# Attention bias added by GpSimd block by block in the QKV stage, and the next block's first one-hots placed ahead of the second residual sum

## The chip, the cores and the metric

The kernel runs on one core of one Trainium2 chip. The metric is the device time of one execution in microseconds (us). The engines are TensorE (PE, its weight loads PEld), VectorE (DVE), ScalarE (ACT), GpSimd (POOL) and SyncE (SP), which only issues transfers.

## The reference, cut to what matters

The input is a graph of 2500 nodes with 256 features and 80000 edges, sorted by destination. One layer of a graph transformer is computed; the last part routes half of the rows through a feed-forward network.

```python
xn = layernorm(x)
# message passing: mean of xn over the sources of each destination
aggr = segment_sum(xn[src], dst) / maximum(counts, 1)[:, None]
gnn = aggr @ W_l.T + xn @ W_r.T + b_r
# linear attention over the whole graph, then a feed-forward network
q, k, v = xn @ Wq + bq, xn @ Wk + bk, xn @ Wv + bv
att = phi(q) @ (phi(k).T @ v) / (phi(q) @ sum(phi(k)))      # per head
x1 = layernorm(xn + att @ Wo + bo) * ln1_g + ln1_b
x2 = layernorm(x1 + relu(x1 @ W1 + b1) @ W2 + b2) * ln2_g + ln2_b
x = x + gnn + x2
# the rows with the highest routing weight go through another network
x = x + routed_ffn(layernorm(x))
```

## The kernel before, in words

The 2500 rows are split into 20 blocks (NT) of 128 rows. The work has three stages: the QKV stage (to about 95 us), the mixing stage (to about 490 us) and the routed network.

**QKV stage.** For step n, VectorE normalises block n of `xn` (L803) and, two steps behind, adds the key bias to the keys in PSUM (L824) and makes the low half of the fp16 copy of `xn` (L826, which counts the semaphore `x16`). Three steps behind it makes `kphi` and `qphi` (L811, L816) from what ScalarE's exponentials (L613, L616) gave. TensorE transposes block n-1 (L1271, counts `xT`), multiplies for keys and values (L1279) and queries (L1287), and accumulates the attention state from `kphi` (L1295). Between these, in steps 1 to 10, VectorE handles the edge lists (L756 to L784, L768 and L774 being additions over 1280 elements). GpSimd makes constants in this stage and then waits until all 20 blocks are counted on `xT` and `x16` (the two waits after L560).

**Mixing stage.** A function `mix` (or `norm_tail` on GpSimd) is written once per engine and called for each step by `steps`: steps 0 to 4 and from 19 on are written out, steps 5 to 18 come from a hardware loop of 7 rounds with two steps each. Several blocks are in flight: in step n the block a = n is aggregated, t1 = n-1 goes through attention and the first norm, t2 = n-2 through the feed-forward network and the second norm, t3 = n-3 through the third.

The aggregation is a product with a 2500 x 128 adjacency matrix, which is made in 8 units per block. For a unit VectorE writes one-hots of sources and keys (`one_hots`, L845: one comparison of 1024 and one of 640 fp16 elements, both inputs in SBUF), TensorE multiplies them (`window`, L1326), and ScalarE copies the result out (L633). After all units TensorE multiplies the adjacency with `xn16` (L1454, L1456).

VectorE's order in a step is written by hand:

1. `heads_and_mean(t1)` (L909 to L920), one-hots 3, `stats3(t3)` (L925 to L927), one-hots 4, `norm3(t3)` (L985 to L991), one-hots 5, 6, 7;
2. `after_attention(t1)`: the first residual sum from PSUM and `xn` with the bias `bo` in it (L934), the graph sum (L938), statistics (L925 to L927);
3. `norm1(t1)`: L944, then L950, which waits for `r1`, the inverse root that GpSimd makes (L542);
4. `after_ff(t2)`: the second residual sum (L957), which waits for TensorE's second feed-forward product (`W2`, L1371) and for `x1b`, then statistics (L959 to L961);
5. one-hots 0 of the next block b = n+1;
6. `norm2(t2)`: L964, then L970, which waits for `r2` (GpSimd, L555) and for `gxb`;
7. one-hots 1 and 2 of the next block.

TensorE's order in a step: transposes of t2 (L1393), windows 0 and 1, first feed-forward product (L1361), transposes of t1 (L1413), windows 2 and 3, products L1421 to L1429, windows 4 and 5, first half of the second feed-forward product (L1371), windows 6 and 7, heads (L1380), second half (L1371, counts `W2`), then the aggregation.

GpSimd's order in a step, in `norm_tail`: `xn` of block n plus `bo`, in place (L532, counts `xnb`, for which L934 of the next step waits); inverse root `r3` (L536) and the addition L538 for t3; inverse root `r1` (L542) and `gxb` (L545) for t1; inverse root `r2` (L555) for t2; `x1b` (L559) for t1. The additions are `tensor_tensor` over 128 x 256 fp32 with both inputs in SBUF.

Of the kernel before, what the change touches and what calls it, by code (L numbers as in the profile page):

```python
# [14 lines left out]
NT = -(-N // P)  # L15
# [71 lines left out]
def after_first(t):  # L87

    return t.j is not None or t.n > 0

def wait(eng, sem, value):

    if not isinstance(value, int) or value > 0:
        eng.wait_ge(sem, value)

def wait_apart(eng, sem, value, met):

    if not isinstance(value, int):
        value = eng.snap(eng.to_reg(value))
    eng.wait_ge(*met)
    eng.wait_ge(sem, value)
# [18 lines left out]
def gps_layer(nc, x, src, dst, w_l, w_r, w_q, w_k, w_v, w_o, w_1, w_2, f_1, f_2, rows, cols, out,  # L123
              xq_d, xg_d, w_d, xb_d):
    f32, f16, i32 = mybir.dt.float32, mybir.dt.float16, mybir.dt.int32
    ALU, ACT = mybir.AluOpType, mybir.ActivationFunctionType
    V, G, A, T = nc.vector, nc.gpsimd, nc.scalar, nc.tensor
    NR = len(ROWS)
    ctx = ExitStack()
    with ctx:  # L130
# [16 lines left out]
        def sem(name):  # L147
            return ctx.enter_context(nc.semaphore(name))
# [3 lines left out]
        xn = xn_m[:, :].rearrange("p (c f) -> p c f", c=NT)  # L152
# [23 lines left out]
        row = {n: rowt[:, i * D:(i + 1) * D] for i, n in enumerate(ROWS)}  # L176
# [143 lines left out]
        s = {n: sem("s_" + n) for n in names}  # L320
# [111 lines left out]
        def _(pool):  # L432
# [68 lines left out]
            assert link.n == link.per, link.n  # L501

            pool.wait_ge(s["flag"], 1)
            fast = pool.value_load(flag[0:1, 0:1], min_val=0, max_val=1)
            with pool.If(fast == 0):
# [8 lines left out]
            def gather_rows(lo, hi):  # L515
                rows_in = xb_d[0:EN, :] if hi <= SURE else xb_d[:, :]
                for c in range(lo, hi):
                    G.indirect_dma_start(gx2[:, c, :], None, rows_in,
                                         bass.IndirectOffsetOnAxis(ap=sid[:, c:c + 1], axis=0)).then_inc(s_gx[c // 2], 16)
# [7 lines left out]

            def norm_tail(st):
                t1, t2, t3 = st.back(1), st.back(2), st.back(3)
                if st.real():  # L530
                    xt = xn[:, bass.ds(st.i, 1), :].rearrange("p a f -> p (a f)")
                    G.tensor_tensor(xt, xt, row["bo"], ALU.add).then_inc(s["xnb"], 1)  # L532
                if t3.real():

                    pool.wait_ge(s["ve3"], t3.done())
                    G.tensor_tensor(rs[:, 2:3], ves[:, 2:3], minus_half[:, 0:1], ALU.pow).then_inc(s["r3"], 1)  # L536
                    wait_apart(pool, s["xn2"], t3.done(), (s["flag"], 1))
                    G.tensor_tensor(xb[:, t3.par, D:2 * D], x2[:, :], xb[:, t3.par, 0:D], ALU.add).then_inc(s["base"], 1)  # L538
                if t1.real():

                    pool.wait_ge(s["ve1"], t1.done())
                    G.tensor_tensor(rs[:, 0:1], ves[:, 0:1], minus_half[:, 0:1], ALU.pow).then_inc(s["r1"], 1)  # L542
                    pool.wait_ge(s["og"], t1.done())
                    wait(pool, s["x2"], t1.back(2).done())
                    G.tensor_tensor(gxb[:, t1.par, :], gx[:, :], cgb[:, :], ALU.add).then_inc(s["gxb"], 1)  # L545
                if st.j is None and st.n == NT + 1:
                    pool.wait_ge(s["sids"], 1)
                    pool.wait_ge(s["agg"], NT)
                    for u in range(2):
                        pool.wait_ge(s_bs[u], 16 * ET1 // 2)  # L550
                    gather_rows(0, 4)
                if t2.real():

                    pool.wait_ge(s["ve2"], t2.done())
                    G.tensor_tensor(rs[:, 1:2], ves[:, 1:2], minus_half[:, 0:1], ALU.pow).then_inc(s["r2"], 1)  # L555
                if t1.real():
                    pool.wait_ge(s["x1"], t1.done())
                    wait(pool, s["y1"], t1.back(1).done())
                    G.tensor_tensor(x1b[:, :], x1[:, t1.par, :], row["b2"], ALU.add).then_inc(s["x1b"], 1)  # L559
            pool.wait_ge(s["const"], NCONST)  # L560
            pool.wait_ge(s["xT"], NT)
            pool.wait_ge(s["x16"], NT)
            steps(pool, NT + 3, norm_tail)

# [154 lines left out]
        def _(dve):  # L720
# [115 lines left out]
            def one_hots(a, w):  # L836

                if w == 0:
                    dve.wait_ge(s["blkc"], a.done())
                if w >= OH or a.j is not None or a.n > 0:  # L840
                    dve.wait_ge(s["win"], a.i * UPB + w + 1 - OH)
                for c, (oh, n) in enumerate(((oh_s, P), (oh_k, KEYS))):
                    of_unit = blk[:, a.par, c, w * TPU * DUP:(w + 1) * TPU * DUP].rearrange("p (e r) -> p e r", r=DUP)
                    grid = [P, TPU, n // DUP, DUP]
                    i = V.tensor_tensor(oh[:, w % OH, :, :].rearrange("p e (m r) -> p e m r", r=DUP),  # L845
                                        iota_n[:, 0:n].rearrange("p (m r) -> p m r", r=DUP).unsqueeze(1).broadcast_to(grid),
                                        of_unit.unsqueeze(2).broadcast_to(grid), ALU.is_equal)
                i.then_inc(s["oh"], 1)
# [104 lines left out]
            def after_ff(t):  # L953
                lk = Chain(dve, s["ln2c"], 2, t.i)
                dve.wait_ge(s["W2"], t.done())
                dve.wait_ge(s["x1b"], t.done())
                V.tensor_tensor(r2[:, :], pY[:, 0:D], x1b[:, :], ALU.add).then_inc(s["y1"], 1)  # L957
                dve.wait_ge(s["y1"], t.done())
                lk(V.bn_stats(bn[:, 1, :], r2[:, :]), met=(s["kvm"], 1))  # L959
                lk(V.bn_aggr(mvs[:, 1, :], bn[:, 1, :]))  # L960
                V.tensor_scalar(ves[:, 1:2], mvs[:, 1, 1:2], EPS, None, ALU.add).then_inc(s["ve2"], 1)  # L961
# [136 lines left out]
            def mix(st):  # L1098
                a, t1, t2, t3 = st, st.back(1), st.back(2), st.back(3)
                step = st.n if st.j is None else None  # L1100
                if step == NT:
                    next_digit(0, 1)
                    count_over(0, 2)
                if t1.real():
                    heads_and_mean(t1)
                if a.real() and after_first(a):
                    one_hots(a, 3)
                if step == NT + 1:
                    totals(0)
                    slots(0)  # L1110
                if t3.real():
                    stats3(t3)
                if step == NT:
                    next_digit(0, 2)
                    count_over(0, 3)
                if a.real() and after_first(a):
                    one_hots(a, 4)
                if t3.real():
                    norm3(t3)
                if a.real() and after_first(a):  # L1120
                    for w in range(5, UPB):
                        one_hots(a, w)
                if step == NT:
                    next_digit(0, 3)
                    count_over(0, 4)
                    next_digit(0, 4)
                    count_over(0, 5)
                if t1.real():
                    after_attention(t1)
                if step == NT - 1:  # L1130
                    search_keys(0)
                if step == NT:
                    next_digit(0, 5)
                    count_over(0, 6)
                if t1.real():
                    norm1(t1)
                if step == NT - 1:
                    count_over(0, 0)
                if step == NT:
                    next_digit(0, 6)  # L1140
                    count_over(0, 7)
                if step == NT + 1:
                    token_ids(0)
                if t2.real():
                    after_ff(t2)
                b = st.back(-1)
                if b.real():
                    one_hots(b, 0)
                if step == NT - 1:
                    next_digit(0, 0)  # L1150
                    count_over(0, 1)
                if step == NT:
                    next_digit(0, 7)
                    masks(0)
                if t2.real():
                    norm2(t2)
                if b.real():
                    one_hots(b, 1)
                    one_hots(b, 2)
                if not after_first(st):  # L1160
                    for g in range(2, WG):
                        key_columns(g)
# [433 lines left out]
```

## Time and profile before

| | |
|---|---|
| median of 3 runs | 574.77 us (572.95 to 575.71) |
| profiled execution, its own time | 576.9 us |
| its span, first to last instruction | 575.1 us |
| mean granted TensorE clock | 0.975 of full speed |
| busy: PE, DVE, ACT, POOL | 527.8, 446.7, 214.2, 168.7 us |

The profile is of one execution. Its own time is 1.8 us above its span, which is what lies around the first and last instruction. A row of the timeline gives the start from the beginning of the span, the duration, the engine, the line, the operation, out<-in, the shape and the number of merged instructions; in square brackets stands how long the engine was idle before it and who ended that. Starts of one engine can lie up to 0.1 us before the end of the instruction ahead, so steps on an engine are taken from start to start.

### The profile page before, as it was taken

The page shows a single profiled execution, that of the slowest core. Times are in us where ns is not written, and L with a number is a line of the kernel's source. Part 1 is how long each engine was busy: PE and PEld are TensorE (multiplying, and loading weights), DVE is VectorE, ACT ScalarE, POOL GpSimd, SP SyncE. Part 2 cuts the span into 40 slices and gives each one's busy share as a digit, 9 for nine tenths or more (in the row PEclk, how much of TensorE's full clock was granted, in tenths as well). Part 3 has the DMA queues.
Part 4 walks back from the last instruction along what each step waited for, and adds up shares of the span by engine and source line. Part 5 has one row for each costly group of instructions (what it writes and reads, how often), then busy time and mean ns, then how long its engine had stood idle before and what let it go on. Part 6 is the DMA issues. An engine that isn't in the chain of part 4 may idle for free.

```text
span 575.1 us, 12824 instructions
## 1 busy us (share of the span) xinstructions
PE 527.8 (92%) x4334; PEld 453.8 (79%) x4334; DVE 446.7 (78%) x1189; ACT 214.2 (37%) x632; POOL 168.7 (29%) x226
## 2 busy tenths in 40 slices
PE   1699998899999999999999999999999968999995
PEld 1467775798898888888888889888888857788884
DVE  4687776687999898999989998989899985474303
ACT  0477885342334323433343334332343211422130
POOL 4760000023322433233423332233323224202502
PEclk9999998899999999999999999999999997799999
DMA  8735422151110111001111011011100002200201
GB/s 256 221 110 166 154 75 65 40 174 29 56 56 28 30 55 55 27 27 55 55 38 44 27 55 55 27 27 55 55 31 17 24 27 82 81 0 26 94 8 37
DMA packets 29563, 36.59 MB, mean 64 GB/s; under 512 B 3480, under 2 KB 24805, under 8 KB 29402
## 3 DMA queue, kind: packets, MB, share of 16 engines
q1 hardware_dynamic: 26298, 29.90, 15.9%
q0 software_dynamic: 2128, 5.22, 2.9%
q10 hardware_dynamic: 1104, 1.06, 0.7%
q8 instruction: 18, 0.29, 0.2%
q14 instruction: 15, 0.12, 0.1%
HBM read 21.83 MB, written 14.32 MB: 63 GB/s over the span
## 4 chain that ended last, share of the span: by engine, by line
issue 39%; PE 30%; POOL 15%; DVE 11%; DMA 2%; ACT 1%; POOLq 1%; DVEq 0%; SPq 0%; ACTq 0%
PE bank L1492 6%; PE bank L1279 6%; PE bank L1503 5%; POOL rs L536 3%; PE bank L1287 3%; POOL xb L538 3%; POOL x1b L559 2%; DVE e L845 2%; POOL gxb L545 2%; POOL xn L532 2%; PE bank L1295 2%; DMA xn<-in_x 2%; POOL rs L542 1%; DVE xb L985 1%; PE bank L1454 1%
## 5 line engine op out<-in xcount | busy, mean ns | idle before, releaser
L845 DVE TENSOR_TENSOR e<-iota_n,blk 128x1024 f16<-128x1024 f16 x320 | 178.7, 613 | 0.8
L1454 PE MATMUL bank<-xn,adj 128*128 128x257 f16 x400 | 91.6, 278 | 0.9 <-issue 0.9
L1456 PE MATMUL bank<-xn,adj 128*128 128x256 f16 x400 | 91.5, 277 | 0.0
L633 ACT ACTIVATE adj<-bank 128x320 f16<-128x320 f32 x152 | 61.9, 443 | 66.3 <-PE bank L1326 66.3
L1361 PE MATMUL bank<-x1t,w 128*128 128x128 f32 x640 | 79.3, 284 | 0.5 <-ACT x1t L673 0.5
L1371 PE MATMUL bank<-w,hid 128*128 128x256 f32 x320 | 77.1, 384 | 0.0
L1361 PEld LDWEIGHTS bank<-x1t,w 128*128 128x128 f32 x640 | 75.9, 198 | 0.8 <-ACT x1t L673 0.7
L1326 PE MATMUL bank<-e 128*128 128x80 f16 x1216 | 61.4, 202 | 10.2 <-DVE e L845 9.9
L1326 PEld LDWEIGHTS bank<-e 128*128 128x128 f16 x1216 | 54.3, 100 | 20.1 <-DVE e L845 13.1
L1371 PEld LDWEIGHTS bank<-w,hid 128*128 128x128 f32 x320 | 57.9, 190 | 6.2
L680 ACT ACTIVATE hid<-bank,colt 128x128 f32<-128x128 f32 x160 | 45.5, 370 | 34.4 <-PE bank L1361 34.4
L673 ACT ACTIVATE x1t<-bank 128x256 f32<-128x256 f32 x20 | 7.7, 383 | 121.6 <-PE bank L1393 121.6
L536 POOL TENSOR_TENSOR rs<-ves,minus_half 128x1 f32<-128x1 f32 x20 | 17.9, 897 | 106.0 <-DVE ves L927 106.0
L542 POOL TENSOR_TENSOR rs<-ves,minus_half 128x1 f32<-128x1 f32 x20 | 14.1, 704 | 116.1 <-DVE ves L927 116.1
L1454 PEld LDWEIGHTS bank<-xn,adj 128*128 128x128 f16 x400 | 39.6, 99 | 7.5 <-issue 1.0
L1456 PEld LDWEIGHTS bank<-xn,adj 128*128 128x128 f16 x400 | 39.6, 99 | 7.2
L1492 PE MATMUL bank<-e,f 128*128 128x256 f32 x160 | 39.7, 400 | 0.7 <-ACT e L699 0.7
L1279 PE MATMUL bank<-io,hid 128*128 128x512 f32 x80 | 39.7, 621 | 0.0
L1492 PEld LDWEIGHTS bank<-e,f 128*128 128x128 f32 x160 | 31.4, 201 | 5.5 <-ACT e L699 1.1
L532 POOL TENSOR_TENSOR xn<-xn,rowt 128x256 f32 (+1 forms) x20 | 17.8, 890 | 52.3 <-DVE xn L826 52.3
L706 ACT ACTIVATE e<-bank,colt 128x256 f32<-128x256 f32 x40 | 16.8, 470 | 41.0 <-PE bank L1492 41.0
L1503 PE MATMUL bank<-f,e 128*128 128x256 f32 x128 | 30.4, 383 | 0.6 <-DVE yo L1182 0.6
(201 smaller groups left out, 874.0 us busy)
## 6 DMA issues: line engine op xcount, KB each, us to landing
xq_d<-hid SPq DMA_DIRECT2D x40, 128.0 KB, 1.8
io<-xq_d SPq DMA_DIRECT2D x40, 128.0 KB, 2.2
xb_d<-xb SPq DMA_DIRECT2D x20, 256.0 KB, 2.1
io<-in_x SPq DMA_DIRECT2D x19, 128.0 KB, 2.1
out<-xb SPq DMA_DIRECT2D x19, 128.0 KB, 1.9
w<-in_w SPq DMA_DIRECT2D x2, 1024.0 KB, 5.7
f<-in_f SPq DMA_DIRECT2D x2, 1024.0 KB, 7.4
xn<-in_x SPq DMA_DIRECT2D x3, 640.0 KB, 12.1
```

The costliest lines, as they stand in the source:

```text
L536: G.tensor_tensor(rs[:, 2:3], ves[:, 2:3], minus_half[:, 0:1], ALU.pow).then_inc(s["r3"], 1)
L633: A.activation(adj[:, a.par, :, w * WPU * W:(w + 1) * WPU * W], pW[w % 2][:, 0:WPU * KEYS].rearrange("p (d c) -> p c d", c=NT), ACT.Copy). ...
L680: i = A.activation(ht[:, m, :], pH[half][:, (m % 4) * P:(m % 4 + 1) * P], ACT.Relu, bias=b1c[:, m:m + 1])
L845: i = V.tensor_tensor(oh[:, w % OH, :, :].rearrange("p e (m r) -> p e m r", r=DUP), iota_n[:, 0:n].rearrange("p (m r) -> p m r", r=DUP).un ...
L1279: i = T.matmul(pKV[t.par][:, :], xt_s[:, t.par, k * P:(k + 1) * P], wkv[:, k, :], start=(k == 0), stop=(k == DK - 1))
L1326: i = T.matmul(pW[w % 2][:, v * KEYS:(v + 1) * KEYS], oh_s[:, w % OH, e, :], oh_k[:, w % OH, e, :], start=(j == 0), stop=(j == TPW - 1))
L1361: i = T.matmul(pH[m // 4][:, (m % 4) * P:(m % 4 + 1) * P], w_sb[:, k, m * P:(m + 1) * P], xt[:, k, :], start=(k == 0), stop=(k == DK - 1))
L1371: i = T.matmul(pY[:, 0:D], ht[:, m, :], w2[:, m, :], start=(m == 0), stop=(m == HK - 1))
L1454: T.matmul(pG[:, 0:D + 1], adj[:, a.par, c, :], xn16[:, c, D:2 * D + 1], start=(c == 0), stop=False)
L1456: i = T.matmul(pG[:, 0:D], adj[:, a.par, c, :], xn16[:, c, 0:D], start=False, stop=(c == NT - 1))
L1492: i = T.matmul(pF[g % 2][:, m % 2 * 2 * P:(m % 2 + 1) * 2 * P], f1[:, k, m * P:(m + 1) * P], x2t[:, q % 2, k, :], start=(k == 0), stop=(k ...
L1503: i = T.matmul(pR[u][:, 0:D], gt[:, q % 2, m, u * P:(u + 1) * P], f2[:, m, :], start=(m == 0), stop=(m == HK - 1))
```

## The change

GpSimd adds the bias in a loop of its own, ahead of everything else that it does after its constants: for block t as soon as that block is counted on `xT` and `x16`. The addition at the head of each step of `norm_tail` goes, and with it the wait for all blocks. On VectorE the one-hots 0 of the next block move from behind `after_ff(t2)` to ahead of it, so that `norm2(t2)` comes right behind `after_ff(t2)` (in steps 2 to 18; in 0 and 1 there is no t2, from 19 on no next block).

```diff
@@ -501,6 +501,11 @@
             assert link.n == link.per, link.n
 
 
+            for t in range(NT):
+                pool.wait_ge(s["xT"], t + 1)
+                pool.wait_ge(s["x16"], t + 1)
+                G.tensor_tensor(xn[:, t, :], xn[:, t, :], row["bo"], ALU.add).then_inc(s["xnb"], 1)
+
             pool.wait_ge(s["flag"], 1)
             fast = pool.value_load(flag[0:1, 0:1], min_val=0, max_val=1)
             with pool.If(fast == 0):
@@ -527,9 +532,6 @@
 
             def norm_tail(st):
                 t1, t2, t3 = st.back(1), st.back(2), st.back(3)
-                if st.real():
-                    xt = xn[:, bass.ds(st.i, 1), :].rearrange("p a f -> p (a f)")
-                    G.tensor_tensor(xt, xt, row["bo"], ALU.add).then_inc(s["xnb"], 1)
                 if t3.real():
 
                     pool.wait_ge(s["ve3"], t3.done())
@@ -558,8 +560,6 @@
                     wait(pool, s["y1"], t1.back(1).done())
                     G.tensor_tensor(x1b[:, :], x1[:, t1.par, :], row["b2"], ALU.add).then_inc(s["x1b"], 1)
             pool.wait_ge(s["const"], NCONST)
-            pool.wait_ge(s["xT"], NT)
-            pool.wait_ge(s["x16"], NT)
             steps(pool, NT + 3, norm_tail)
 
 
@@ -1141,11 +1141,11 @@
                     count_over(0, 7)
                 if step == NT + 1:
                     token_ids(0)
-                if t2.real():
-                    after_ff(t2)
                 b = st.back(-1)
                 if b.real():
                     one_hots(b, 0)
+                if t2.real():
+                    after_ff(t2)
                 if step == NT - 1:
                     next_digit(0, 0)
                     count_over(0, 1)
```

## Rows read from the trace of the kernel before

**Rows 1.** Windows, middle of the mixing stage; after the length: PE, PEld, DVE, ACT, POOL busy, clock, DMA share, GB/s.
```profile
200.00:300.00 100.00, 96.77 (x928) 87.05 (x927) 91.33 (x226) 37.70 (x111) 32.05 (x37) 1.00 0.13 43
```

**Rows 2.** Waits, 200 to 400 us: total us, times, longest us.
```profile
PE bank L1326 <- DVE e L845: 6.3, 15, 0.5
DVE x L950 <- POOL rs L542: 5.5, 11, 0.5
```

**Rows 3.** Timeline, VectorE, one step of the mixing stage and the next two L957.
```profile
355.57 0.15 DVE L927 TENSOR_SCALAR ves<-mvs 128x1 f32<-128x1 f32 x1
...
356.62 0.89 DVE L950 SCALAR_TENSOR_TENSOR x<-x1a,rs,rowt 128x256 f32<-128x256 f32 x1 [0.50 <-POOL rs L542]
357.53 0.42 DVE L957 TENSOR_TENSOR r<-bank,x1b 128x256 f32<-128x256 f32 x1
...
358.74 0.15 DVE L961 TENSOR_SCALAR ves<-mvs 128x1 f32<-128x1 f32 x1
...
360.46 0.83 DVE L970 SCALAR_TENSOR_TENSOR x<-z,rs,gxb 128x256 f32<-128x256 f32 x1
361.22 2.62 DVE L845 TENSOR_TENSOR e<-iota_n,blk 128x1024 f16<-128x1024 f16 x4
363.76 0.15 DVE L909 TENSOR_SCALAR den<-bank 128x8 f32<-128x8 f32 x1
...
370.05 3.09 DVE L845 TENSOR_TENSOR e<-iota_n,blk 128x1024 f16<-128x1024 f16 x6
...
375.50 0.89 DVE L950 SCALAR_TENSOR_TENSOR x<-x1a,rs,rowt 128x256 f32<-128x256 f32 x1 [0.50 <-POOL rs L542]
376.34 0.42 DVE L957 TENSOR_TENSOR r<-bank,x1b 128x256 f32<-128x256 f32 x1
...
394.98 0.42 DVE L957 TENSOR_TENSOR r<-bank,x1b 128x256 f32<-128x256 f32 x1
```

**Rows 4.** Timeline, GpSimd, the same step.
```profile
356.50 0.72 POOL L545 TENSOR_TENSOR gxb<-gx,cgb 128x256 f32<-128x256 f32 x1
...
360.01 1.00 POOL L559 TENSOR_TENSOR x1b<-x,rowt 128x256 f32<-128x256 f32 x1
360.98 0.90 POOL L532 TENSOR_TENSOR xn<-xn,rowt 128x256 f32 x1
```

**Rows 5.** Timeline, TensorE, window 1 and the end of W2.
```profile
362.89 0.46 PE L1326 MATMUL bank<-e 128*128 128x80 f16 x8 [0.51 <-DVE e L845]
...
374.41 1.89 PE L1371 MATMUL bank<-w,hid 128*128 128x256 f32 x8
```

**Rows 6.** Timeline, VectorE, L957 in two of the written-out steps.
```profile
152.15 0.42 DVE L957 TENSOR_TENSOR r<-bank,x1b 128x256 f32<-128x256 f32 x1
...
170.43 0.42 DVE L957 TENSOR_TENSOR r<-bank,x1b 128x256 f32<-128x256 f32 x1
```

**Rows 7.** Timeline, GpSimd in the QKV stage: last constant, first two additions.
```profile
40.10 0.18 POOL L499 TENSOR_SCALAR_AFFINE_SELECT br_last<-rowt 128x1 f32<-128x1 f32 x1
92.57 1.41 POOL L532 TENSOR_TENSOR xn<-xn,rowt 128x256 f32<-128x256 f32 x2 [52.29 <-DVE xn L826]
```

**Rows 8.** Timeline, VectorE in the QKV stage.
```profile
39.52 0.71 DVE L826 SCALAR_TENSOR_TENSOR xn<-xn 128x256 f16<-128x256 f32 x1
40.15 1.48 DVE L768 TENSOR_TENSOR adj<-adj,e 128x1280 f32<-128x1280 f32 x1
...
42.00 0.42 DVE L811 SCALAR_TENSOR_TENSOR oh<-oh 128x256 f32<-128x256 f32 x1
...
47.89 0.43 DVE L811 SCALAR_TENSOR_TENSOR oh<-oh 128x256 f32<-128x256 f32 x1
```

**Rows 9.** Timeline, TensorE in the QKV stage: the products that wait for L811.
```profile
42.47 0.71 PE L1295 MATMUL bank<-oh 128*128 128x129 f32 x4
...
49.12 0.61 PE L1295 MATMUL bank<-oh 128*128 128x129 f32 x4
```

**Rows 10.** Waits of VectorE, whole span.
```profile
DVE oh L811 <- ACT oh L616: 15.3, 13, 2.0
```

## The prediction

> **What bounds the kernel now.** I read the busy shares first: TensorE is busy for 92% of the span, VectorE for 78% (446.7 of 575.1 us). The windows of the mixing stage say more: of 100 us TensorE is busy 96.8 and VectorE 91.3 [rows 1], so either could set the pace, and only the waits tell which. There TensorE waits for VectorE's one-hots, 15 times and 6.3 us in 200 us, while no wait of VectorE for TensorE is listed; VectorE waits for GpSimd's inverse root, 0.5 us in each step [rows 2]. The timeline gives the period: L957 starts at 357.53, 376.34 and 394.98, 18.73 us a step on average [rows 3]. In 200 us there are 10.7 steps, so TensorE's 6.3 us of waits are 0.59 a step and its own work would need 18.14.
>
> One wait is hidden from the table. TensorE's second half of L1371 ends at 376.30 [rows 5] and L957, which needs it, starts at 376.34 [rows 3]. So the step is also a ring: W2, L957, one-hots 0, norm2, one-hots 1, window 1 (which waited 0.51 us), and 13.4 us of TensorE's work from 362.89 to the next W2 at 376.30 [rows 5]. From L957 to window 1 it is 362.89 - 357.53 = 5.36; with 13.41 and 0.04 that is 18.81, the distance of these two L957. VectorE's own row of work is as long within 0.1 us: L957 starts 0.91 after L950, whose duration is 0.89 [rows 3]. The change cuts the ring, and then VectorE's own sequence decides.
>
> **A cost that no wait shows** is the collision of VectorE and GpSimd. Six one-hot instructions (three units) with GpSimd silent take 3.09, so a unit is 1.03 and from start to start 1.00. Four at 361.22 take 2.62, to the next start 2.54 [rows 3], though two units should need 2.00. GpSimd's bias addition runs from 360.98 to 361.88 beside them [rows 4]: it costs VectorE 0.54. Likewise L950 takes 0.89 beside `gxb` at 356.50 and L970 0.83 beside `x1b` at 360.01 [rows 3, 4]. The end of L950, 357.51, less 0.42, the duration of a plain 256-element instruction such as L957, is 357.09, so an addition of 0.72 us holds VectorE up until about 0.55 after its start.
>
> The Trainium skill (SBUF — State Buffer, section Who interferes with whom) says that a VectorE instruction with two SBUF inputs and a GpSimd instruction that reads SBUF exclude each other for the whole instruction. The trace agrees that one blocks the other, but shows 0.55 of the 0.72.
>
> **The change in the mixing stage, for one step of the loop.** All from start to start [rows 3].
>
> - L950 to L957: before 0.91 here and 0.84 a step later, from 375.50 to 376.34 (mean 0.875). After, one-hots 0 come between: 0.84 + 1.00 = 1.84. That is +0.965. W2 now has a further microsecond and isn't waited for.
> - L961 to L970: before 360.46 - 358.74 = 1.72, with one-hots 0 covering GpSimd's inverse root `r2`. That cover is gone. The nearest row is the same pattern in norm1: from L927 at 355.57 to L950 at 356.62 it is 1.05, 0.50 of it idle. I take 1.05: -0.67.
> - L970 to one-hots 1: before 361.22 - 360.46 = 0.76. `x1b` will now start right behind `r2`, ahead of L970, as `gxb` does before L950, so 0.84: +0.08. If `x1b` didn't hit it, a free 0.42: -0.35.
> - One-hots 1 and 2 to L909: before 2.54, after 2.00, since the bias addition is gone and `x1b` is over: -0.54. If something else takes its place: 0.
>
> The sum is -0.165 a step, a period of 18.57. TensorE's 18.14 stays below it, and the ring without one-hots 0 is 1.21 + 1.05 + 0.84 + 1.00 + 13.4 = 17.5, where 1.21 is L957 to L961; neither binds. Fourteen steps come from the loop: -2.3 us. The three written-out steps 2 to 4 have a period of 18.28 [rows 6], tied with the ring in the same way and with a shorter way from L961 to L970; I take -0.1 for them together. Mixing stage: **-2.4 us**. On GpSimd 0.9 us a step goes, but nobody waited for that: the engine is idle between. One-hots 0 need the copied keys, which ScalarE makes at the start of its step, before L957; that stays covered. No transfer is moved.
>
> **The change in the QKV stage.** GpSimd is through its constants at 40.3 and idle for 52.29 us [rows 7]; the adds, 20 of 0.7, fit in. What they cost is what they block. By 40.3 four blocks have been counted on `x16` (L826 at 39.52 is the fourth, block 3 [rows 8]), so four additions come in one go, behind L768, which holds VectorE until 41.63 [rows 8]; then one per step of some 3.5 us. VectorE is full there, and `kphi` (L811) is made just in time: it ends at 42.42 and L1295 starts at 42.47. Two steps on it ends at 48.32 for a product at 49.12: slack 0.80 [rows 8, 9]. By then six additions will have run. Bounds: 0, if they fall beside instructions that don't collide, and 6 x 0.55 - 0.80 = 2.5. I take four of six at 0.45 less the slack, 1.0 us, as one or two of VectorE's five small instructions per step read PSUM or one SBUF input only. TensorE is without a gap in this stage, so what it loses isn't regained: **+1.0 us**. Later on VectorE waits for ScalarE's exponentials anyway, 15.3 us over 13 steps [rows 10], which covers 0.55 per step. If that cover were gone, 14 x 0.55 = 8 us would be at stake.
>
> The Trainium skill (SBUF — State Buffer, same section) speaks against this move: by its rule each of the six would hold VectorE for its whole length, and the term would be 3.5 us in place of 1.0 (the third rival below).
>
> **Sum.** The profiled execution took 576.9 us, 575.1 of it span. -2.4 + 1.0 = -1.4: 575.5 for such an execution. It is 2.1 above the median of the runs shown; from the median, 574.77, it is **573.4 us** (-0.24%). A measurement of this kernel can tell about 0.5% (2.9 us) from no change.
>
> **Rivals.**
>
> - *The r2 wait takes the gain, slower.* VectorE stands for 0.5 us before L970, and one-hots 1 are still held up, because GpSimd's `x1b` moves into the bias addition's place. Then each step has +0.375 instead of -0.165: 14 x 0.375 + 3 x 0.5 = 6.8, with 1.0 from the QKV stage 582.5. It decides as soon as more than 0.165 of the 0.54 stays. For it: GpSimd's `x1b` took 1.00 where `gxb` took 0.72, so it can be drawn out. Against: one-hots 1 start 0.84 later than L970, and an addition is off after 0.55. 0.10.
> - *TensorE becomes the bound.* If `x1b` comes before L970 is ready and holds it up by nothing, VectorE's period is 18.14, TensorE's own. Then 14 x 0.59 + 3 x 0.38 = 9.4, less 1.0: 566.4. Against: the same pattern before L950 has 0.89 in every step. 0.08.
> - *The adds cost far more in the QKV stage,* where each of the early six holds VectorE up for its full 0.72, the duration of `gxb` alone [rows 4]: 6 x 0.72 - 0.80 = 3.5, with the mixing stage +1.1, 575.9. Against: the additions before L950 and one-hots 1 cost 0.41 to 0.54. 0.12, and within 0.5%.
> - *Nothing in the QKV stage, and more in the mixing stage:* -2.4 and the 0.1 to 0.2 us a step by which W2 and `r3` waits differ between odd and even steps, so -3 to -4.5: 571. 0.12.
> - The forecast itself: 0.58.
>
> **How the numbers follow.** Faster by over 0.5% (below 571.9): 0.08 + 0.12 less the part of it above 571.9, 0.18 in all. Slower by over 0.5% (above 577.6): 0.10 and a little for a lost cover in the QKV stage, 0.13. Within: 0.69. The forecast's own range is 571.5 to 575.5; with the third and fourth rivals and the spread of the medians it is 570.8 to 577.0. The first two rivals stay outside.
>
> **What would show it.** Right: L532's successor in 20 rows between 41 and 93 us; an idle of about 0.5 before L970 in each step, ended by L555, and its duration 0.89; four one-hots in 2.1 instead of 2.62; a distance of L957 of 18.5 to 18.6; TensorE's wait for one-hots moved from window 1 to window 5, still some 0.4 a step; the first aggregation about 1 us later than before. Wrong: L970 at 0.5, or four one-hots still at 2.6, or L957 at a distance of 18.14 with VectorE waiting for W2, or the QKV stage ending more than 2.5 us later.

## The result, and the profile after

The changed kernel takes 569.98 us (median of 11 runs, 566.48 to 572.57), the kernel before beside it 574.52 (11 runs, 572.64 to 576.02): a ratio of 0.9921, interval 0.9894 to 0.9947. It is faster by 4.5 us or 0.8%, more than the 0.5% that can be told from no change. I had given that 0.18. The predicted 573.4 is 3.4 us too high, and the range ended 0.8 us above the result. The profiled execution took 570.1 us, 568.4 of it span, at a granted clock of 0.986.

**One step of the loop.** VectorE of the changed kernel, a step and the next L957; it answers to [rows 3]:

```profile
371.29 0.88 DVE L950 SCALAR_TENSOR_TENSOR x<-x1a,rs,rowt 128x256 f32<-128x256 f32 x1 [0.49 <-POOL rs L544]
372.10 1.08 DVE L845 TENSOR_TENSOR e<-iota_n,blk 128x1024 f16<-128x1024 f16 x2
373.11 0.41 DVE L957 TENSOR_TENSOR r<-bank,x1b 128x256 f32<-128x256 f32 x1
374.29 0.15 DVE L961 TENSOR_SCALAR ves<-mvs 128x1 f32<-128x1 f32 x1
...
375.34 0.88 DVE L970 SCALAR_TENSOR_TENSOR x<-z,rs,gxb 128x256 f32<-128x256 f32 x1 [0.50 <-POOL rs L557]
376.15 2.08 DVE L845 TENSOR_TENSOR e<-iota_n,blk 128x1024 f16<-128x1024 f16 x4
378.15 0.15 DVE L909 TENSOR_SCALAR den<-bank 128x8 f32<-128x8 f32 x1
...
391.44 0.41 DVE L957 TENSOR_TENSOR r<-bank,x1b 128x256 f32<-128x256 f32 x1
```

GpSimd beside it, where [rows 4] had three rows (L557 is now `r2`, L561 `x1b`):

```profile
374.52 0.72 POOL L557 TENSOR_TENSOR rs<-ves,minus_half 128x1 f32<-128x1 f32 x1 [2.63 <-DVE ves L961]
375.22 0.72 POOL L561 TENSOR_TENSOR x1b<-x,rowt 128x256 f32<-128x256 f32 x1
```

The four intervals that the prediction had named are there. L950 to L957 is 1.82 (predicted 1.84). L961 to L970 is 1.05, 0.50 of it a wait that did not exist before. L970 to the one-hots is 0.81 (0.84), with L970 drawn out to 0.88 by `x1b`. The four one-hot instructions take 2.08 instead of 2.62. VectorE's waits for both roots stand side by side in the table of waits, 200 to 400 us, and TensorE's wait of [rows 2] has shrunk from 6.3 to 4.0:

```profile
DVE x L950 <- POOL rs L544: 5.5, 11, 0.5
DVE x L970 <- POOL rs L557: 5.5, 11, 0.5
PE bank L1326 <- DVE e L845: 4.0, 16, 0.3
```

**The QKV stage.** GpSimd now works where it was idle for 52 us [rows 7]: six additions in a row, then one for each block, the last at 93.31.

```profile
41.55 5.41 POOL L507 TENSOR_TENSOR xn<-xn,rowt 128x256 f32<-128x256 f32 x6
47.39 1.84 POOL L507 TENSOR_TENSOR xn<-xn,rowt 128x256 f32<-128x256 f32 x1 [0.43 <-DVE xn L826]
...
93.31 0.72 POOL L507 TENSOR_TENSOR xn<-xn,rowt 128x256 f32<-128x256 f32 x1 [2.60 <-DVE xn L826]
```

On VectorE `kphi` (L811) took 0.42 [rows 8]; beside the additions it takes twice that, and others are longer too. The same instructions took, in the kernel before, 0.82 (L771), 0.41 (L803), 0.43, 0.42, 0.42 and 0.41:

```profile
42.56 1.35 DVE L771 TENSOR_SCALAR e<-adj 128x1280 f32<-128x1280 f32 x1
43.94 0.70 DVE L803 TENSOR_SCALAR xn<-xn,mv,rstd 128x256 f32<-128x256 f32 x1
44.57 0.94 DVE L811 SCALAR_TENSOR_TENSOR oh<-oh 128x256 f32<-128x256 f32 x1
45.43 0.94 DVE L816 SCALAR_TENSOR_TENSOR hid<-oh 128x256 f32<-128x256 f32 x1
46.30 0.41 DVE L824 TENSOR_TENSOR oh<-bank,rowt 128x256 f32<-128x256 f32 x1
46.63 0.61 DVE L826 SCALAR_TENSOR_TENSOR xn<-xn 128x256 f16<-128x256 f32 x1
```

When it began L811 at 44.57, GpSimd was at one of the six additions:

```profile
44.45 0.78 POOL L507 TENSOR_TENSOR xn<-xn,rowt 128x256 f32<-128x256 f32 x1
```

And TensorE, which did not wait here before [rows 9], waits for L811 twice; the third wait, at the end of the stage, stood in the kernel before too (1.92 at 94.87), so the prediction's "without a gap" holds for the early part alone.

```profile
38.01 0.71 PE L1295 MATMUL bank<-oh 128*128 128x129 f32 x4
...
45.56 0.71 PE L1295 MATMUL bank<-oh 128*128 128x129 f32 x4 [0.54 <-DVE oh L811]
49.77 0.71 PE L1295 MATMUL bank<-oh 128*128 128x129 f32 x4 [0.66 <-DVE oh L811]
...
95.65 0.71 PE L1295 MATMUL bank<-oh 68*128 68x129 f32 x4 [1.92 <-DVE oh L811]
```

**Where the time went.** I cut every trace at the same landmarks: the QKV stage from the fourth group of L1295 (38.01 here; the expectations below call it the second) to the last one (95.65); the mixing stage from the first L957 to the first L1335; the last part from there to the first L1511. "Period" is the distance of L957 in the loop, over 14 steps. The stretch between the first two stages isn't in the table: it took 39.0 and 35.8 us in the two profiles of the unchanged kernel. It goes with TensorE's clock: 34.4 us in e11, where no part of it is at 1.2 GHz, 35.7 to 36.1 in the nine profiles with 3.4 us at 1.2 GHz, 37.8 after the change with 6.8, and 38.7 (e9) and 39.0 (before) with 10.2.

| us | QKV stage | period | mixing | last part |
|---|---|---|---|---|
| before | 55.88 | 18.71 | 318.9 | 110.0 |
| before, second profile (e5) | 55.72 | 18.72 | 319.1 | 109.8 |
| after | 57.64 | 18.47 | 314.2 | 108.4 |
| after, second profile (e9) | 57.42 | 18.48 | 314.4 | 108.3 |
| e1, bias move alone | 58.22 | 18.18 | 310.0 | 107.1 |
| e2, one-hots move alone | 56.11 | 19.01 | 323.3 | 107.0 |
| e3, after, additions later | 55.77 | 18.48 | 314.4 | 108.5 |
| e10, e3's second profile | 56.15 | 18.48 | 314.3 | 108.5 |
| e4, after, additions ahead of roots | 59.56 | 17.89 | 305.8 | 109.2 |
| e6, e1 with additions later | 55.78 | 18.19 | 310.1 | 107.0 |
| e7, e6 with additions ahead of roots | 55.97 | 17.89 | 305.8 | 109.0 |
| e8, e3 with additions ahead of roots | 56.15 | 17.89 | 305.8 | 109.1 |
| e11, after, additions doubled | 60.44 | 18.48 | 314.4 | 108.4 |

After less before: +1.76 in the QKV stage, -4.75 in the mixing stage, -1.6 in the last part, together -4.6; the medians say -4.5. The spans of the two profiles differ by 6.8: the rest is the stretch left out (-1.2) and an earlier start (-1.0), which differ as much between profiles of one kernel. Mixing stage and last part repeat within 0.2 us in a second profile of a kernel, the QKV stage within 0.4. My forecast had +1.0, -2.4 and 0.

### The profile page after: what moved, and what is told of

It reads as the page before. It is cut to its first block, busy times and chain, and to the rows that moved or that the text cites. A ratio compares the mean times of both kernels' runs of the same rounds, so it can differ in the third digit from the quotient of the medians.

```text
span 568.4 us, 12843 instructions
## 1 busy us (share of the span) xinstructions
PE 524.1 (92%) x4334; PEld 450.9 (79%) x4334; DVE 442.7 (78%) x1189; ACT 214.4 (38%) x632; POOL 161.6 (28%) x226
## 4 chain that ended last, share of the span: by engine, by line
issue 42%; PE 27%; DVE 13%; POOL 13%; DMA 2%; ACT 1%; POOLq 1%; DVEq 0%; SPq 0%; ACTq 0%
PE bank L1492 6%; PE bank L1503 5%; PE bank L1279 5%; POOL rs L538 3%; POOL xb L540 3%; POOL gxb L547 2%; PE bank L1287 2%; DVE e L845 2%; POOL x1b L561 2%; DMA xn<-in_x 2%; POOL rs L544 1%; DVE xb L985 1%; POOL rs L557 1%; PE bank L1295 1%; PE bank L1454 1%
## 5 line engine op out<-in xcount | busy, mean ns | idle before, releaser
L845 DVE TENSOR_TENSOR e<-iota_n,blk 128x1024 f16<-128x1024 f16 x320 | 172.4, 593 | 0.6 <-PE bank L1326 0.6
L538 POOL TENSOR_TENSOR rs<-ves,minus_half 128x1 f32<-128x1 f32 x20 | 17.9, 896 | 111.5 <-DVE ves L927 111.5
L544 POOL TENSOR_TENSOR rs<-ves,minus_half 128x1 f32<-128x1 f32 x20 | 14.0, 700 | 116.5 <-DVE ves L927 116.5
L557 POOL TENSOR_TENSOR rs<-ves,minus_half 128x1 f32<-128x1 f32 x20 | 13.9, 695 | 52.9 <-DVE ves L961 52.9
```

## The experiments

The theory: the bias move gains in the mixing stage and costs in the QKV stage by the collision alone; the one-hots move brings a wait for `r2`. The main rivals: the one-hots move is the one that gains; the additions in the QKV stage cost nothing, and the stage is longer by chance.

### Each half alone

e1 is the changed kernel with the one-hots put back:

```diff
+                if t2.real():
+                    after_ff(t2)
                 b = st.back(-1)
                 if b.real():
                     one_hots(b, 0)
-                if t2.real():
-                    after_ff(t2)
```

> The bias additions move to the QKV stage, the one-hots stay where they were. Theory (blocked VectorE): the four one-hots behind L970 take 2.1 instead of 2.62 us, L970 needs no wait, so the distance of two L957 in the loop falls from 18.73 to about 18.2, where the ring through W2 and TensorE's own 18.1 hold it; 14 x 0.5 = 7 us less, 1.8 us more in the QKV stage, so some 5 us below the kernel before (569.5) and no slower than the full change. Rival A (the new place of the one-hots brings the gain): distance stays at 18.7, 1.8 us more in the QKV stage, about 576. Rival B (the gain was TensorE's clock and not the change): distance 18.4 to 18.5 at best and a time that follows the granted clock only.

Measured: 565.18 us, ratio 0.9847 (0.9817 to 0.9878). That is 4.8 us below the whole change, and the two intervals are apart. It is also 4.3 below what I expected: the period is the expected one, but the steps at the edge gain too, and the last part is 2.9 shorter than before the change. VectorE in e1:

```profile
368.18 0.42 DVE L957 TENSOR_TENSOR r<-bank,x1b 128x256 f32<-128x256 f32 x1
...
371.13 0.83 DVE L970 SCALAR_TENSOR_TENSOR x<-z,rs,gxb 128x256 f32<-128x256 f32 x1
371.88 2.08 DVE L845 TENSOR_TENSOR e<-iota_n,blk 128x1024 f16<-128x1024 f16 x4
...
386.28 0.42 DVE L957 TENSOR_TENSOR r<-bank,x1b 128x256 f32<-128x256 f32 x1
```

L970 has no wait, and the one-hots take 2.08, free of the bias addition as in the whole change.

e2 is the kernel before with only the one-hots moved, the last hunk of the diff.

> Only the one-hots move, the bias additions stay in the mixing stage. Theory: VectorE's wait for r2 before L970 is exposed (0.5 us) and nothing is given back, distance of L957 about 19.1, 14 x 0.37 = 5 us more, 1 us less in the last steps: about 578.5 to 580. Rival A (the place of the one-hots brings the gain by cutting the ring): distance 18.5, about 571. Rival B: the distance stays at 18.7, 574.

Measured: 576.15 us, 1.0058 (1.0036 to 1.0081), slower, though by less than expected: the period is 19.01, close to the 19.1 expected, and the last part 3.0 shorter than before the change.

```profile
379.12 0.89 DVE L970 SCALAR_TENSOR_TENSOR x<-z,rs,gxb 128x256 f32<-128x256 f32 x1 [0.50 <-POOL rs L555]
379.93 2.61 DVE L845 TENSOR_TENSOR e<-iota_n,blk 128x1024 f16<-128x1024 f16 x4
```

Both at once: the new wait, and the four one-hots still at 2.61, because the bias addition is still beside them. In the mixing stage the halves add up: -8.9 for the bias, +4.4 for the one-hots, -4.5 against -4.75 measured. **In the mixing stage the bias move earns it all, and the one-hots move gives half of it back.**

### What the additions cost in the QKV stage

e3 lets GpSimd make the same additions seven blocks later, past the stretch in which VectorE is full:

```diff
             for t in range(NT):
-                pool.wait_ge(s["xT"], t + 1)
-                pool.wait_ge(s["x16"], t + 1)
+                pool.wait_ge(s["xT"], min(t + 8, NT))
+                pool.wait_ge(s["x16"], min(t + 8, NT))
```

> The full change, but the addition for block t waits until block t+7 is counted on x16 (the last blocks until all 20 are), so that none runs before 53 us. Theory (the early additions block VectorE where kphi is just in time): the two waits of L1295 for L811 (0.54 and 0.66 us) go, the QKV stage is 1.8 us shorter, about 568.2. Rival (VectorE is filled anywhere in this stage): the waits appear later, about 570.

Measured: 569.55 us, 0.9911 (0.9887 to 0.9934). The stage is 55.77 again, as before the change, with the same 20 additions in it; what costs is when they run. TensorE's early waits are gone but for 0.15:

```profile
40.18 0.71 PE L1295 MATMUL bank<-oh 128*128 128x129 f32 x4 [0.15 <-DVE oh L811]
...
95.95 0.71 PE L1295 MATMUL bank<-oh 68*128 68x129 f32 x4 [2.01 <-DVE oh L811]
```

Yet the median is only 0.4 below the changed kernel, the intervals overlap, and the 570 of the rival is nearer than the theory's 568.2. e6 is e1 with the same edit:

> Bias additions in the QKV stage but each 8 blocks late, one-hots where they were. Theory: distance of L957 18.2 as in the run with the bias alone, and the QKV stage 1.8 to 2.3 us shorter than there: about 563. Rival (the early additions cost nothing that stays): as the bias alone, 565.

Measured: 564.73 us, 0.9827 (0.9802 to 0.9852); the stage falls from 58.22 to 55.78, the median from e1 by 0.45, again to the rival's number (565) and not the theory's (563). A third pair, side by side on one chip, the changed kernel (e9) and e3 again (e10):

> The changed kernel again, on the same chip as the next two. Theory: QKV stage (second to last L1295) 57.6 us, against 55.8 without early additions, distance of L957 18.47, and from the first L1335 to the first L1511 108.4 us, 1.5 less than the kernel before. Rival (the 1.5 us of the last part are chance): that part is 109.9 or another value.

> The additions 8 blocks late, again. In the first comparison the stage was 1.8 us shorter and the time only 0.4. Theory (the rest was lost to a later start of the stage and TensorE's lower clock there, by chance): in direct comparison it is 1 to 2 us faster than the changed kernel. Rival (what is won in the stage is lost at its start or end whenever the additions are late): again within 0.5 us, with the second L1295 at 40 and not 38 us.

Measured: e9 570.89 us, 0.9938 (0.9908 to 0.9969); e10 568.65, 0.9904 (0.9869 to 0.9939). Here the difference is 2.2 us. The three pairs agree in sign and in the stage (1.3 to 2.4 us), but in no pair are the intervals apart. What blurs the medians is the clock, which differs from one execution to the next, and each execution has its own mean granted clock on record. At 0.986 the changed kernel (the first comparison and e9) took 570.1, 570.2, 570.9 and 571.2 us, with the additions later (e3, e10) 568.2 to 569.2 in seven executions; at 0.983 it is 571.8 twice against 569.9 to 570.1 in three. At equal clock the later additions are worth some 1.9 us, what the stage says. e10's rival, that the gain is lost at the start of the stage, has its landmark at 39.70 as it said, but e9, without the edit, has it at 40.06 and e7, with it, at 38.07.

e11 doubles the suspected cost. Behind each early addition GpSimd makes a second one of the same size, which the output doesn't need:

```diff
                 G.tensor_tensor(xn[:, t, :], xn[:, t, :], row["bo"], ALU.add).then_inc(s["xnb"], 1)
+                G.tensor_tensor(gxb[:, 0, :], row["b2"], row["bo"], ALU.add).then_inc(s["dup"], 1)
+                pool.wait_ge(s["dup"], t + 1)
```

> The full change, and behind each of the 20 bias additions in the QKV stage another addition of the same size into gxb, which nobody reads before it is written anew. Theory (each early addition blocks VectorE): the early part of the stage loses about twice as much, so the QKV stage is 59.5 to 61.5 us and the time 2 to 3.5 us above the changed kernel. Rival (the 1.8 us come from GpSimd's constants or another wait): 57.6 us and the same time.

Measured: 571.51 us, 0.9962 (0.9937 to 0.9987). The stage is 60.44, 2.8 longer, and the mixing stage is untouched. The time is only 0.6 above e9 beside it, where 2 to 3.5 were expected, and the intervals overlap; in the two profiles the stretch between the stages, 34.4 us against 38.7, takes the loss back. At a mean clock of 0.983 it is 573.2, 573.5 and 574.6 against 571.8 twice. TensorE waits for VectorE in the early products (L1297 is L1295's second form, L813 that of L811):

```profile
43.44 0.71 PE L1297 MATMUL bank<-oh 128*128 128x129 f32 x4 [0.66 <-DVE oh L813]
...
52.26 0.71 PE L1297 MATMUL bank<-oh 128*128 128x129 f32 x4 [1.20 <-DVE oh L813]
```

The stage takes 55.7 to 56.2 us in the eight profiles without early additions, 57.4 to 59.6 in the four with them (after, e9, e1, e4) and 60.4 with twice as many. The rival of chance falls. The 59.56 of e4 has something more in it: behind a wait for L811 TensorE's clock fell to 1.2 GHz for 3.4 us, and four products that take 1.88 elsewhere took 3.40:

```profile
44.84 0.72 PE L1295 MATMUL bank<-oh 128*128 128x129 f32 x4 [2.00 <-DVE oh L811]
...
45.78 3.40 PE L1279 MATMUL bank<-io,hid 128*128 128x512 f32 x4
```

### The collision in the mixing stage

`gxb` and `x1b` cost VectorE 0.4 us each. They start behind a root, just as VectorE gets that root; ahead of it, beside the statistics, they might be free. e4 swaps them in GpSimd's row of work; shown is `gxb`, and `x1b` is moved ahead of `r2` alike:

```diff
-                    pool.wait_ge(s["ve1"], t1.done())
-                    G.tensor_tensor(rs[:, 0:1], ...ALU.pow).then_inc(s["r1"], 1)
                     pool.wait_ge(s["og"], t1.done())
...
                     G.tensor_tensor(gxb[:, t1.par, :], ...ALU.add).then_inc(s["gxb"], 1)
+                    pool.wait_ge(s["ve1"], t1.done())
+                    G.tensor_tensor(rs[:, 0:1], ...ALU.pow).then_inc(s["r1"], 1)
```

> The full change, and on GpSimd gxb (L547) goes ahead of the inverse root r1, x1b (L561) ahead of r2, so that they run beside VectorE's statistics, which read one input. Theory: L950 and L970 take 0.48 instead of 0.89 each, VectorE's own sequence falls to 17.7 us, and TensorE's 18.1 becomes the distance of L957: 14 x 0.37 = 5 us less than the full change, about 565. Rival A (the additions delay the roots that VectorE waits for): the idle before L950 and L970 grows from 0.5 to 0.9 and nothing is won, 570. Rival B (L950 and L970 are long for another reason than GpSimd's additions): both stay at 0.89, 570.

Measured: 563.7 us, 0.9795 (0.9752 to 0.9838), 6.3 us below the changed kernel. VectorE in e4:

```profile
365.64 0.49 DVE L950 SCALAR_TENSOR_TENSOR x<-x1a,rs,rowt 128x256 f32<-128x256 f32 x1 [0.50 <-POOL rs L547]
...
369.46 0.48 DVE L970 SCALAR_TENSOR_TENSOR x<-z,rs,gxb 128x256 f32<-128x256 f32 x1 [0.50 <-POOL rs L561]
...
385.01 0.42 DVE L957 TENSOR_TENSOR r<-bank,x1b 128x256 f32<-128x256 f32 x1 [0.16 <-PE bank L1371]
```

GpSimd in e4:

```profile
364.02 0.72 POOL L545 TENSOR_TENSOR gxb<-gx,cgb 128x256 f32<-128x256 f32 x1 [3.77 <-DVE gx L938]
364.83 0.72 POOL L547 TENSOR_TENSOR rs<-ves,minus_half 128x1 f32<-128x1 f32 x1
```

L950 and L970 both fall from 0.88 to 0.48: **the collision cost 0.40 each.** `gxb` still takes its 0.72, but ends ahead of the root. The waits of 0.50 for the roots stay; they are the root's own time. In every other step VectorE now waits for TensorE's second product (W2), which it did in the loop neither before nor after the change, and no wait of TensorE for one-hots is listed: at 17.89 TensorE is the bound.

e7 and e8 put this together with the later additions, e7 with the one-hots in their old place, e8 with them moved:

> As the run before it in this list, and gxb and x1b ahead of the inverse roots. Theory: L950 and L970 at 0.48, VectorE needs 17.4 us a step, and TensorE's own 17.9 sets the distance of L957, 0.3 us less than 18.2: 14 x 0.3 = 4 us, about 559. Rival (TensorE is the bound already): 563.

> The full change with the additions 8 blocks late and gxb and x1b ahead of the inverse roots. Theory: the QKV stage is back to 55.8 us between the second and the last L1295, the distance of L957 17.9, TensorE's own, so 2 to 3 us less than the full change with the early additions and the new order on GpSimd: about 561, and as fast as the order with the one-hots behind the second residual sum within 1 us, as the place of the one-hots no longer matters once TensorE is the bound. Rival (the exposed wait for r2 still costs): 2 us and more slower than that.

Measured: e7 560.61 us, 0.9771 (0.9738 to 0.9803); e8 560.48, 0.9750 (0.9723 to 0.9777). Both have a period of 17.89. With TensorE as the bound, the place of the one-hots is worth nothing either way. These are the best versions, 2.3 and 2.5% below the kernel before and some 9.5 us below the changed one.

### How far a repeat strays

> The kernel before, unchanged, for a second profile of it. The three stages are compared with the first: up to the first L1380, to the first next-digit count (L1335), to the first L1511. If TensorE's clock explains what the steps of the mixing stage do not, the distance of L957 is again 18.73 and the stretches at 96 to 116 us and from 453 us on differ from the first profile by 1 to 3 us with the granted clock; if the clock is a property of the kernel, they are equal to it within 0.3 us.

Measured: 574.06 us, 1.0003 (0.9973 to 1.0033), for the kernel before, unchanged. So 0.3% is what a ratio can stray here, and the 0.4 us by which e3's median differs from the changed kernel's say nothing by themselves. Each of the two readings in the expectation holds for one place: the last part repeats within 0.2 us, the stretch between the stages is 3.2 apart.

## Why the prediction was wrong

The direction in both stages was right. The loop gave 1.1 us more than forecast, the steps at the edge 1.2 more, the QKV stage cost 0.8 more, and the last part, forecast at nothing, gave 1.6: together 3.1 of the 3.4 us. Without those 1.6, which come from the clock, the result would have been 571.6 and inside the range, so that it fell outside is in part chance.

**"Fourteen steps come from the loop: -2.3 us": mis-sized.** The loop gave -3.4, 0.243 a step instead of 0.165. No single interval was far off. In the step shown they are +0.945 where I had +0.965 (taking 0.875 for before, as there), -0.67 as predicted, +0.05 for +0.08 and -0.54 as predicted: -0.215. The means of the 14 steps are +0.94, -0.68, +0.055 and -0.53, with -0.015 more from L957 to L961; the rest of the step, L909 to the next L950, takes 11.61 before and after. The sum is a small difference of large terms, so errors of 0.01 to 0.03 in each are half of it. And each is multiplied by 14.

**The steps at the edge, not counted.** Of the mixing stage's -4.75, 3.41 are the loop's and 0.18 those of the written-out steps ahead of it, where I had 0.1. The rest, 1.16, is in one interval that I had left out, from the last L957 of the loop to the next: 20.06 before (432.43 to 452.49) and 18.90 after (428.39 to 447.29). There is no next block by then, so the +0.965 of one-hots 0 is not paid, while the step's other parts still gain. Its counterpart is the first block for which the one-hots come early, in step 2, and there they were free. Before:

```profile
133.88 0.42 DVE L957 TENSOR_TENSOR r<-bank,x1b 128x256 f32<-128x256 f32 x1 [1.85 <-PE bank L1371]
```

After:

```profile
131.50 1.08 DVE L845 TENSOR_TENSOR e<-iota_n,blk 128x1024 f16<-128x1024 f16 x2
...
133.43 0.42 DVE L957 TENSOR_TENSOR r<-bank,x1b 128x256 f32<-128x256 f32 x1 [0.84 <-PE bank L1371]
```

They went into the wait for W2; 1.85 became 0.84, and L957 came no later.

**"+1.0 us" for the QKV stage: mis-sized, the mechanism right.** It was +1.76, and in this profile nearly all of it falls between two products of TensorE: from L1295 at 41.48 to that at 49.77 it is 8.29, and was 6.65 in the kernel before (42.47 to 49.12, [rows 9]), +1.64; the next two steps add 0.13, the later ones nothing. On VectorE L811 went from 41.02 to 49.30 in 8.28 where it had been 5.89 (42.00 to 47.89, [rows 8]): 2.39 lost to the additions. Less the slack that is 1.6: the slack of 0.80 held. What failed is "four of six at 0.45", 1.8 in place of 2.39. The count was off too: L826 at 39.52 is the fifth and not the fourth, and by the third of these L811 seven additions have run and not six. I had spared two of six "as one or two of VectorE's five small instructions per step read PSUM or one SBUF input only". The one that reads PSUM (L824) is indeed spared, 0.41. L803 and L771, with one tensor as input each, are not: 0.70 for 0.41 and 1.35 for 0.82. The Trainium skill (SBUF — State Buffer, section Who interferes with whom), by which I had the 3.5 of the third rival, has the one that comes second blocked for the other's whole instruction. The runs agree but for 0.13 to 0.25 us. What VectorE loses is what is left of the addition when VectorE's instruction begins, less that much: L811 at 44.57 had 0.66 left and lost 0.53, the first of the four one-hots in the kernel before 0.66 and 0.53, L950 0.60 and 0.40, L803 at 43.94 0.55 and 0.30. So the 0.55 of 0.72 in the prediction is no sign that an addition lets go early. And where VectorE began first, the addition paid: the seventh, beside L774, took 1.84. So the seven additions cost VectorE 2.39, 0.34 each, and not 0.72 each as in the third rival.

**The last part, not foreseen.** No instruction of it was changed, and it is 1.6 us shorter. The same 32 products, before:

```profile
475.39 6.62 PE L1361 MATMUL bank<-x1t,w 128*128 128x128 f32 x32
```

and after:

```profile
469.95 5.47 PE L1361 MATMUL bank<-x1t,w 128*128 128x128 f32 x32
```

The windows of those stretches (30 us; after the length PE, PEld, DVE, ACT, POOL busy, clock, DMA share, GB/s) show the difference, the granted clock. Before:

```profile
470.00:500.00 30.00, 24.69 (x122) 21.11 (x121) 17.95 (x67) 7.54 (x18) 10.76 (x13) 0.77 0.25 77
```

After:

```profile
465.00:495.00 30.00, 23.65 (x130) 20.31 (x128) 17.67 (x64) 8.40 (x20) 10.74 (x13) 0.89 0.25 78
```

The mean of 0.77 is made of two stretches at 1.2 GHz of some 7 us each, that of 0.89 of two of 3.4.

**The rivals.** "The r2 wait takes the gain" failed by its condition: `x1b` was over when the one-hots began, 2.08. Its kernel exists all the same: in e2, where the bias addition is still there, the period is 19.01, and the kernel is slower. The same 16 matmuls of windows 0 and 1 take 0.89 in e1, where no wait of its matmuls for one-hots is listed, and 0.74 in e8. "The adds cost far more" failed by 3.5 against 1.76. "Nothing in the QKV stage, and more in the mixing stage" had the mixing stage's -3 to -4.5 nearly right, but by another mechanism: the wait for `r3` that was to give it is 1.5 us in 200 both before and after. Its QKV half was wrong, so that its 571 is the closest number by luck, by errors that cancel with the clock.

**What would show it.** 20 rows of additions, the wait before L970 and its 0.88, one-hots at 2.1: as predicted. The distance of L957 is 18.47, just under the 18.5 to 18.6. TensorE's wait did not move from window 1 to window 5. It stood before both already in the kernel before, 0.51 [rows 5] and 0.23, and stands before both now, at 0.2 to 0.3, 0.37 a step in all where I had said 0.4. Before:

```profile
371.19 0.46 PE L1326 MATMUL bank<-e 128*128 128x80 f16 x8 [0.23 <-DVE e L845]
```

After:

```profile
366.98 0.46 PE L1326 MATMUL bank<-e 128*128 128x80 f16 x8 [0.23 <-DVE e L845]
...
377.28 0.46 PE L1326 MATMUL bank<-e 128*128 128x80 f16 x8 [0.30 <-DVE e L845]
```

## What to carry to other kernels

Cost the two halves of a change apart and run them apart: here one was worth -8.9 us and the other +4.4, and their sum looked like a small success of both. A step moved ahead of another also uncovers what it had hidden; look at which root or transfer it stood in front of. Where two engines share operand access, the order on the *idle* engine is a lever: moving GpSimd's additions ahead of its inverse roots, with no instruction more or less, brought 6.3 us on top of the change's 4.5 (e4). Where the clock differs between executions, compare those with the same mean clock before calling a small gain lost. And the steps at the ends of a loop need their own line in the sum.

## What the runs showed of the hardware

**The clock in the last part goes with the kernel, and repeats.** The last part is the same code in all 13 profiles, yet takes 109.8 and 110.0 us in both profiles of before, 108.3 to 108.5 in the five of the changed kernel with its old GpSimd order (after, e3, e9, e10, e11), 107.0 to 107.1 in e1, e2 and e6, and 109.0 to 109.2 in e4, e7 and e8. The traces have one or two stretches at 1.2 GHz, of 3.4 or 7 us, 20 to 40 us after the mixing stage. The sums of the three stages meet the medians in some kernels: for e1, -8.9 + 2.3 - 2.9 = -9.5, and -9.2 measured; for e2 +4.4 + 0.2 - 3.0 = +1.6, and +1.8; within 0.6 us also in e4, e7, e8 and e11. In others they don't: -5.8 against -5.0 in e10, -6.2 against -4.8 in e3, -11.9 against -9.7 in e6, -4.7 against -2.7 in e9. The sums leave out the start and the stretch between the stages, where the clock changes from one execution to the next. What in the mixing stage decides which pattern follows stays open; no run was made for it.

**Which VectorE instructions GpSimd's additions hold up.** Those with two SBUF tensors (L811, L816, L950, L970, the comparisons of L845) are held up, by 0.35 to 0.55. The statistics (L925 and L959, one tensor) are not: beside `gxb` and `x1b` in e4 they take 0.41 and 0.43, as without them. Nor is L824, one input in PSUM and one in SBUF. But L803 and L771 are, by 0.3 to 0.5, though they have one tensor as input. Both are of the kind TENSOR_SCALAR, between two tensors in SBUF. L771 handles 1280 elements in 0.82, where L768, with two tensors, takes 1.48 [rows 8]; L803, with 256 in 0.41, is no faster than L811. Whether the faster way of working is what collides wasn't tested.
